# Which engine issues the loads of a depthwise convolution, and how early its small matrices are asked for

## The edit

ScalarE issues the loads of `x_c` and of `x1`, which SyncE issued before; the chunk of `x1` is 4 channels in place of 8. The small matrices have four buffers in place of two, and two of them are filled ahead, as before; the wait for a free buffer is on the pair four back. SyncE issues the small matrices of a pair in the step in which it issues the corners of the pair before it, ahead of them, and the corners come one step earlier in its program. The weights of the experts are issued in five parts at channels 17, 19, 21, 23 and 25, where they were one burst at 20, and their first arithmetic moves from channel 32 to 36.

```diff
--- before.py
+++ after.py
@@ -57,11 +57,12 @@
 CONV_EPS = 1e-5 * W_SCALE * W_SCALE
 LNC_EPS = 1e-6
 PLACES = 2
-SMALL_RING = 2
+SMALL_RING = 4
+SMALL_FIRST = 2
 RING = 3
 PER_LOAD = 4
 HALF_ROWS = ROWS // 2
-X1_CHUNK = 8
+X1_CHUNK = 4
 
 GROUPS, GB = 5, 3
 OWN = 2
@@ -151,11 +152,11 @@
 SMALL_LOADS = 5
 
 
-def load_pair(sp, x_tile, channel_buffers, n):
+def load_pair(eng, x_tile, channel_buffers, n):
 
     (x_c, taps, small_taps, x_loaded, t_loaded, small_loaded) = channel_buffers
     first = 2 * n % PER_LOAD
-    sp.dma_start(x_c[:, n % PLACES], x_tile[2 * n // PER_LOAD, :, first:first + 2, :]).then_inc(x_loaded[n % PLACES], 16)
+    eng.dma_start(x_c[:, n % PLACES], x_tile[2 * n // PER_LOAD, :, first:first + 2, :]).then_inc(x_loaded[n % PLACES], 16)
 
 
 def norm_statistics(nc, x_tile, w_large, w_small, lines, small_lines, pix_mean, pix_rstd, tiles_set, tile_x, ident,
@@ -221,7 +222,7 @@
                 load_pair(sp, x_tile, channel_buffers, n)
             for c in range(1, RING):
                 load_taps(sp, lines, channel_buffers, c)
-            for n in range(1, SMALL_RING):
+            for n in range(1, SMALL_FIRST):
                 load_small_taps(sp, small_lines, channel_buffers, n)
 
         @block.scalar
@@ -400,9 +401,9 @@
                 "small_done", "large_done", "x1_done", "x1_squared", "x1_summed"))
         experts = prepare_experts(nc, ctx)
         block = ctx.enter_context(nc.Block())
-        PREPARE, MOVE, SPREAD, CONVOLVE, MOMENTS, VARIANCE, FINISH = 0, 1, 3, 4, 5, 6, 7
-
-        EXPERTS_LOADED, EXPERTS_HALVED = 20, 32
+        PREPARE, MOVE, X1_LOADED, SPREAD, CONVOLVE, MOMENTS, VARIANCE, FINISH = 0, 1, 2, 3, 4, 5, 6, 7
+
+        EXPERTS_LOADED, EXPERTS_HALVED = (17, 19, 21, 23, 25), 36
         BIASES_PLACED = (4, 7, 10, 13)
 
         first_of_pair = lambda stage: lambda c: stage(c // 2) if c % 2 == 0 else None
@@ -467,33 +468,24 @@
 
         @block.sync
         def _(sp):
-            def load_next(n):
-
-                if n + PLACES < PAIRS:
-                    sp.wait_ge(centred, n + 1)
-                    load_pair(sp, x_tile, channel_buffers, n + PLACES)
-
             def load_rest(c):
 
-                if c % X1_CHUNK == 0:
-                    n = c // X1_CHUNK
-                    sp.dma_start(x1[:, n * X1_CHUNK:(n + 1) * X1_CHUNK, :], x_own[n]).then_inc(x1_loaded[n % 2], 16)
-                if c == EXPERTS_LOADED:
-                    experts.load(sp)
+                if c in EXPERTS_LOADED:
+                    experts.load(sp, EXPERTS_LOADED.index(c))
                 if c in BIASES_PLACED:
                     place_biases(sp, bias_dram, rel_bias, placed, BIASES_PLACED.index(c))
 
             def load_next_small_taps(n):
 
-                if n + SMALL_RING < PAIRS:
-                    sp.wait_ge(conv_done, 2 * n + 2)
-                    load_small_taps(sp, small_lines, channel_buffers, n + SMALL_RING)
+                if n >= SMALL_FIRST:
+                    before(sp, conv_done, 2 * (n - SMALL_RING) + 2)
+                    load_small_taps(sp, small_lines, channel_buffers, n)
 
             for n, t in ((0, scale), (1, shift)):
                 sp.dma_start(t[:], (bn_scale, bn_shift)[n].rearrange("(o c) f -> o (c f)", o=1).broadcast_to([PIX, 2 * C])
                              .rearrange("p (c f) -> p c f", f=2)).then_inc(params_loaded, 16)
-            staggered(C, [(end_of_pair(lambda n: corners_moved(sp, n)), MOVE + 1), (first_of_pair(load_next), MOVE), (first_of_pair(lambda n: edges_moved(sp, n)), MOVE), (load_rest, MOMENTS),
-                          (end_of_pair(load_next_small_taps), MOMENTS)])
+            staggered(C, [(first_of_pair(load_next_small_taps), PREPARE), (end_of_pair(lambda n: corners_moved(sp, n)), MOVE),
+                          (first_of_pair(lambda n: edges_moved(sp, n)), MOVE), (load_rest, MOMENTS)])
             sp.wait_ge(placed, len(BIASES_PLACED) * 16)
 
         @block.gpsimd
@@ -588,6 +580,18 @@
                 if n == 0:
                     high_of(0)
 
+            def load_next(n):
+
+                if n + PLACES < PAIRS:
+                    act.wait_ge(centred, n + 1)
+                    load_pair(act, x_tile, channel_buffers, n + PLACES)
+
+            def load_x1(c):
+
+                if c % X1_CHUNK == 0:
+                    n = c // X1_CHUNK
+                    act.dma_start(x1[:, n * X1_CHUNK:(n + 1) * X1_CHUNK, :], x_own[n]).then_inc(x1_loaded[n % 2], 16)
+
             def spread_high(c):
                 if c > 0:
                     high_of(c)
@@ -651,8 +655,9 @@
             act.wait_ge(tiles_set, 1)
             act.wait_ge(eps_set, 1)
             act.wait_ge(tile_mask_made, 1)
-            staggered(C, [(first_of_pair(halves), PREPARE), (spread_high, SPREAD), (end_of_pair(finish), FINISH), (copy_large, CONVOLVE),
-                          (copy_small, CONVOLVE), (load_next_taps, SPREAD), (end_of_pair(deviation), VARIANCE)])
+            staggered(C, [(first_of_pair(halves), PREPARE), (first_of_pair(load_next), PREPARE), (spread_high, SPREAD), (end_of_pair(finish), FINISH),
+                          (copy_large, CONVOLVE), (copy_small, CONVOLVE), (load_next_taps, SPREAD), (load_x1, X1_LOADED),
+                          (end_of_pair(deviation), VARIANCE)])
 
         @block.vector
         def _(dve):
@@ -1819,11 +1824,12 @@
     loaded, scaled, halved, step, drawn = (
         sem(f"m0_{n}") for n in ("loaded", "scaled", "halved", "step", "drawn"))
 
-    def load(sp):
-        for e in range(EXPERTS):
+    def load(sp, e):
+        if e < EXPERTS:
             sp.dma_start(first[0:C, e * HID:(e + 1) * HID], w1[e]).then_inc(loaded, 16)
             sp.dma_start(second[:, e], w2[e].rearrange("(m p) c -> p m c", p=128)).then_inc(loaded, 16)
             sp.dma_start(bias2[:, e:e + 1], b2[e].rearrange("(n o) -> n o", o=1)).then_inc(loaded, 16)
+            return
         sp.dma_start(first[C:BIASED, :], b1.rearrange("(o e) n -> o (e n)", o=1).broadcast_to([2, EXPERTS * HID])).then_inc(loaded, 16)
         sp.dma_start(gate[0:C, :], gate_w).then_inc(loaded, 16)
         sp.dma_start(gate[C:BIASED, :], gate_b.rearrange("(o n) -> o n", o=1).broadcast_to([2, EXPERTS])).then_inc(loaded, 16)
```

## What the kernel has to compute

```python
def _dw_conv_bn(x, w, gamma, beta):          # w: (96, 1, k, k)
    k = w.shape[-1]; p = k // 2
    y = conv_general_dilated(x, w, padding=((p, p), (p, p)), feature_group_count=96)
    mean = jnp.mean(y, axis=(0, 2, 3), keepdims=True)
    var = jnp.var(y, axis=(0, 2, 3), keepdims=True)
    return (y - mean) * rsqrt(var + 1e-5) * gamma + beta

x = x + _dw_conv_bn(_ln_c(x), w_large, ...)  # k = 31
      + _dw_conv_bn(_ln_c(x), w_small, ...)  # k = 5
...
out = jnp.einsum('bse,ebsd->bsd', masked, y) # 4 experts, w1 96 x 384, w2 384 x 96 each
```

## The kernel as it stood

| | before |
|---|---|
| median of 3 runs | 1685.42 us |
| profiled execution, its own time | 1684.87 us |
| its span, slowest core (core 2) | 1683.1 us |
| spans of the 8 cores | 1659.2 to 1683.1 us |
| mean granted TensorE clock of the cores | 0.939 to 0.949 |
| busy: PE, DVE, ACT, POOL | 1467.5, 1246.7, 1046.5, 463.3 us |
| moved by the core's DMA engines | 204.01 MB, 121 GB/s mean |
| convolution, first to last large product | 117.8 to 870 us |

### One profiled run, no edit

One profiled execution on the slowest core, in us unless ns is written; L12 is line 12 of the kernel. 1 busy time (PEld: TensorE's weight loads), 2 busy tenths in 40 slices (PEclk: granted clock), 3 DMA queues, 4 the chain that ended last, 5 costly groups with the idle time before them and its releaser, 6 DMA issues. The chain is left out here.

```text
span 1683.1 us, 33594 instructions; the slowest of 8 cores (1659.2 to 1683.1 us)
## 1 busy us (share of the span) xinstructions
PE 1467.5 (87%) x12114; PEld 983.1 (58%) x12114; DVE 1246.7 (74%) x2647; ACT 1046.5 (62%) x1643; POOL 463.3 (28%) x612
## 2 busy tenths in 40 slices
PE   5857989799899899899986879977989886799998
PEld 2325667576666577667664535535666664466665
DVE  6865667577676577667646988978999995488888
ACT  3534555455555465555544648956888885688886
POOL 5000221212222122212226831102555554111110
PEclk9988999899999999999997989987999997599999
DMA  9998999999999999999960000000000000011212
GB/s 249 249 218 193 206 225 224 211 214 224 208 222 202 215 229 232 213 226 229 210 134 1 1 1 1 1 1 2 3 3 3 3 2 2 16 55 55 55 55 59
DMA packets 77958, 204.01 MB, mean 121 GB/s; under 512 B 17204, under 2 KB 36344, under 8 KB 77618
## 3 DMA queue, kind: packets, MB, share of 16 engines
q1 hardware_dynamic: 49756, 106.37, 26.6%
q10 hardware_dynamic: 28038, 95.50, 25.6%
HBM read 169.38 MB, written 4.89 MB: 104 GB/s over the span
## 5 line engine op out<-in xcount | busy, mean ns | idle before, releaser
L538 PE MATMUL p_large<-tile_x,p_matrices 128*128 128x240 f16 (+5 forms) x1440 | 430.6, 299 | 13.5 <-DVE p_matrices L684 13.5
L539 PE MATMUL p_large<-tile_x,p_matrices 128*128 128x240 f16 (+5 forms) x1440 | 430.4, 299 | 0.0
L540 PE MATMUL p_large<-tile_x,p_matrices 128*128 128x240 f16 (+5 forms) x1440 | 429.4, 298 | 0.0
L511 POOL TENSOR_TENSOR x<-x,p_small_part 128x336 f32<-128x336 f32 x47 | 43.1, 917 | 582.8 <-ACT p_small_part L648 582.8
L599 ACT ACTIVATE p_matrices<-taps 128x1920 f16<-128x1920 f16 x96 | 172.4, 1796 | 28.5 <-issue 28.5
L538 PEld LDWEIGHTS p_large<-tile_x,p_matrices 128*128 128x128 f16 x1440 | 147.0, 102 | 69.0 <-ACT p_matrices L599 14.2
L692 DVE BATCH_NORM_STATS2 p_part<-p_y 128x6 f32<-128x448 f32 x96 | 60.2, 627 | 170.6 <-PE p_means L578 89.1
L539 PEld LDWEIGHTS p_large<-tile_x,p_matrices 128*128 128x128 f16 x1440 | 142.3, 99 | 55.0 <-issue 3.9
L540 PEld LDWEIGHTS p_large<-tile_x,p_matrices 128*128 128x128 f16 x1440 | 142.4, 99 | 51.7 <-issue 5.0
L1790 POOL TENSOR_TENSOR a_p_lo<-a_p_f,a_p_hi 128x384 f16<-128x384 f32 x128 | 114.3, 914 | 120.3 <-ACT a_p_f L1641 119.6
L621 ACT ACTIVATE p_y<-p_large 128x336 f32<-128x336 f32 x96 | 42.4, 442 | 148.1 <-PE p_large L540 148.1
(11 more groups left out here) (354 smaller groups left out, 4019.0 us busy)
## 6 DMA issues: line engine op xcount, KB each, us to landing
taps<-lines ACTq DMA_DIRECT2D x186, 480.0 KB, 9.0
x_c<-in_x_tile SPq DMA_DIRECT2D x48, 448.0 KB, 9.0
p_ring_x<-tile_x SPq DMA_DIRECT2D x192, 83.5 KB
m_gates<-gates SPq DMA_DIRECT2D x16, 588.0 KB, 4.9
p_x_in<-in_x_tile SPq DMA_DIRECT2D x20, 448.0 KB, 8.3
x<-in_x_own SPq DMA_DIRECT2D x12, 672.0 KB, 10.4
p_ring_x<-tile_x SPq DMA_DIRECT2D x96, 75.5 KB
p_x_in<-in_x_tile SPq DMA_DIRECT2D x20, 336.0 KB, 9.8
```

The costliest lines, as they stand in the source:

```text
L538: pe.matmul(out, t_hi, hi, start=first, stop=False)
L539: pe.matmul(out, t_hi, lo, start=False, stop=False)
L540: return pe.matmul(out, t_lo, hi, start=False, stop=last)
```

## Expected

It took TensorE's waits for small products, fed by SyncE's in-order queue, as the loss, and nearly full transfer engines (share 0.97) as limiting the gain to 20 to 27 us. Taking 18 us off 1685 gave 1667 us, range 1645 to 1687.

## Measured

Run time went up by 1.2%.

The changed kernel takes 1703.03 us (median of 4 runs, 1701.57 to 1705.13), the kernel before 1683.82 us beside it. The ratio is 1.0115, 95% interval 1.0087 to 1.0143: slower by 19 us, where 1667 us was forecast. Ratios here leave out runs in which one die ran at a lower clock.

A forecast was written before the change was run, and what follows sets the result against it.

The forecast's parts named there:

- the 54 us of waits for small products: TensorE in the convolution: 54.1 us of waits for the first small product, most expected to go.
- 18 us off the time: Convolution: the gain taken, below the 20 to 27 us bound, as part of the wait returns at large products.
- the bulk ahead of the edges in SyncE's queue: SyncE's queue: bulk loads lie ahead of the small transfers; SyncE stands 143.3 us for edges before it can issue corners.
- the small matrices could be asked for early and free of charge: SyncE: small matrices asked for two to three channels earlier, their issue put where SyncE stood waiting 143.3 us.
- the burst of the experts' weights: Convolution: the burst of the experts' loads was said to show as TensorE busy 86 us of 100.
- at most 20 to 27 us come off: Transfer engines, 200 to 870 us: 27 us less at 226 GB/s in place of 217, 20 by share 0.97 alone.
- 226 GB/s: Transfer engines: rate in the best stretches of 200 to 870 us, against 217 overall; gives 643 us for 670.
- The way to the other side: ScalarE's queue: channels' matrices land late, TensorE waits 0.3 us more a channel, 1714 us; slower by over 0.5%: chance 0.11.
- nothing behind the convolution would move: Behind the convolution: no change in time expected; the change acts in the convolution only.
- the price of issuing: ScalarE: about 1 us a pair for issuing the loads, off the path.
- 870 us: Convolution: taken to run from 118 to 870 us, its 96 channels taking 752 us.
- 93 us missing and not 75: Convolution: 752 us against 677 at 7.05 us a channel; of the missing 75 us, 54.1 are small-product waits.

## Review

### Why the change was slower, and where the prediction failed

The main cause: the loads of the pair's input and of the residual input went from SyncE's queue to ScalarE's. Moved alone, they make the kernel 1.34% slower (1.0102 to 1.0166), and the whole change without them is at 1.0001 (0.9978 to 1.0024). The whole change cost 1.15%. It is not the time of issue: with the pair's input issued about 17 us later, still by ScalarE, the convolution took 777.5 us, near the changed kernel's 781.2 and not the 761.1 of before.

What the traces show of the way: TensorE needs the corners of the ring for each pair's first small product, and on the slowest core the ring's semaphore was the last to come in all 18 waits of over 0.3 us before, and in all 22 after. The small matrices were not the last in any of them. Edges and corners are small transfers in SyncE's queue. From the edges' first packet on, that queue got 149 GB/s before and 82 after, and ScalarE's queue 70 and then 125. In the mean of the cores the edges had landed 12.3 us after their issue and then 13.2, the corners 8.6 and then 11.5. Late corners alone cost nothing: with the load of the pair's input moved behind the edges, but in SyncE's queue, they landed after 11.1 us and the time stayed. TensorE's waits for small products rose from 54.8 to 64.2 us in the mean of the cores, and a pair from 15.87 to 16.27 us on the slowest. The Trainium skill has a rule for this: each transfer engine takes turns between the queues that have work for it, a packet at a time (DMA: Bandwidth & Descriptors, "Queues, rings and completion order"). By that rule, a queue of small packets loses beside one that always holds large ones, and the measured rates agree.

The waits explain 9 of the 20 us in the mean of the cores. The other part shows as a lower granted clock in the convolution, 0.96 to 0.97 on the cores before and 0.92 to 0.96 after: what TensorE did not spend waiting rose from 693 to 704 us, and 693 us at the mean clock of before (0.962) would be 704 at that of after (0.947). The cores differ. Two of them had a clock of 0.92 and 0.93 and waits no longer than before (48.9 and 46.8 us); on the other six the waits were 70 us in the mean. The convolutions took 782.1 and 779.7 us on the two, as long as the others'. So the pace seems to be set outside TensorE.

The best candidate is SyncE's own chain: edges issued, landed, corners issued, next edges issued. In 200 to 800 us on the slowest core SyncE waited 143 us for its edges before and 211 after, and for anything else only 4.6 and 0.8 us, so there this chain takes all of a pair's time. From the edges' issue to the corners' it took 12.6 us before and 13.2 after in the mean of the cores, and from there to the next edges 3.2 in both. That adds up to 15.8 and 16.4 us a pair in the middle of the convolution; over all 48 pairs the convolution grew by 0.4 us a pair. No run shows that a shorter chain gives a shorter time.

Point by point:

- The prediction expected most of the 54 us of waits for small products to go, and took 18 us off the time for it. This is the step that failed: they rose to 64 us, and the time by 19. It took the bulk ahead of the edges in SyncE's queue for the cause of their late landing. With that bulk gone their first packet came 2.3 us after their issue and not 4.9, but it had been no slower to wait behind the bulk than it was to share the engines with it: the edges ended later without it. Moving the load of the pair's input behind the edges within the same queue changed nothing either (1.0014).
- It expected that the small matrices could be asked for early and free of charge where SyncE stands 143 us for edges. They did land 22.5 us ahead of their product in place of 6.4. They were not what TensorE waited for, so this brought nothing.
- It read TensorE's 86 busy us of 100 between 300 and 400 us as the burst of the experts' weights. With the weights spread these were 82 us after the change, and 90 with the bulk loads back in SyncE's queue; the time of that kernel was the same as before (1.0001), so the spread brought nothing that can be measured.
- The prediction held that the bytes are the same and the transfer engines nearly full, so at most 20 to 27 us come off. The bound was sound as a bound, but it took 226 GB/s as reachable with any mix of queues. After the change the cores moved 213 GB/s in 200 to 800 us where they had moved 219, at a mean share of 0.958 in place of 0.965.
- The way to the other side was named: the channels' matrices late in ScalarE's queue, 1714 us. The time came near it (1703 us) by another way, since the large products waited no longer than before and the small ones did; that the number is near is luck. The wait for these matrices is real only behind the other: with the ring's columns spread over more transfer engines, the large products waited 34.1 us in place of 13.5.
- That nothing behind the convolution would move held (793.9 and 793.7 us). So did the price of issuing: ScalarE's issues of the two loads took 34 us in 200 to 800 us, 0.9 us a pair.
- The convolution's end was misread as 870 us, an edge of the window asked for. It was 887, so 96 channels at 7.05 us leave 93 us missing and not 75.

What stays open: whether SyncE's chain is what sets the pace. With the corners copied from the tile and no wait for edges, the changed kernel took 1714.6 and 1720.5 us. That cut added four issues a pair, and issuing alone then took 507 of SyncE's 600 us. It also made the corners eight transfers of two partitions in place of four of four. The count of 4-byte packets stayed, 9552 in both, so each ran on half as many engines. That narrow transfers cost time was shown separately, 0.5% for two of them a pair. Which of these made this cut fail was not shown. Nor is it excluded that the transfer engines are the limit and carry this mix less well: their share was 0.965 and 0.958 in the mean of the cores. Against it stands only that slower kernels had lower shares, 0.93 with the corners from the tile.

### What to carry to other kernels

Ask of a load that moves to another queue what runs beside it there and what runs beside those it leaves; bytes ahead of a small urgent transfer in its own queue may cost no more than the same bytes in the other queue. Look at which transfer the product really waits for, before giving buffers to one that lands in time. A short transfer whose outermost size is 2 runs on few of the transfer engines, by the count of 4-byte packets here: cutting two a pair so that the outermost size is 8 gained 0.5%, although it meant two more issues.

### What the runs showed of the hardware

- Two transfers of 16 partitions whose source is read as 2 x 8 rows, cut into four of 8, left 28 more 4-byte packets a pair and made the kernel before 0.47% faster (0.9953).
- The same bytes in another order on one queue cost 2.85%; in the trace a wait for a free buffer (165.3 us in 600) then stood ahead of urgent transfers.
- A load of 448 KB a pair, issued 4 us behind the small transfers in their own queue, cost nothing (1.0014). Issued 5 us behind them in the other queue, where the residual input went too, it left the convolution 16 us longer (777.5 and 761.1 us).
- A lower granted clock need not lengthen a stage that is paced elsewhere: 0.92 and 0.96 gave convolutions of 782.1 and 780.7 us on two cores of one run. On the first of them SyncE did wait 29 us for other engines, and under 1 us on the second.
